# Cross-attention and FFN on one core: the last four slots of attention written out by themselves

## The chip, the cores and the metric

The kernel runs on one core of a Trainium2 chip. The metric is the device time of one execution in microseconds; times of before are the median of three runs. "Profile" is one more execution, recorded by the hardware profiler.

## The reference

With x of 2 x 2048 x 512, a context of 2 x 128 x 512 and a mask over the 128 keys:

```python
x = x + xattn(layernorm(x), ctx, ctx, mask)   # 16 heads of 32; q, k, v, o: x @ W.T + b; softmax over 128 keys
x = x + relu(layernorm(x) @ W1 + b1) @ W2 + b2   # 512 -> 2048 -> 512
```

All of it is float32.

## The kernel before

Every large product is made of three fp32r matmuls (`three`, L566 to L572: low by high, high by low, high by high), so each operand exists as a high and a low half; ScalarE or VectorE makes the high half, VectorE or GpSimd the low one.

**Attention** runs over 8 blocks of 512 tokens (4 tiles of 128). A block has 16 units, one for each head: a unit is a 128 x (4 tiles x 128 keys) piece of scores. The code of each engine is a loop over 16 slots u. In a slot, each engine does its own part for units at different stages:

- VectorE (DVE): `read_scores` reads the scores of units from their PSUM banks and takes the negated maxima (semaphore `maxed`; 8 instructions a unit, L1184), `invert` makes the reciprocals of the sums of the unit one slot back (L1173), and `late` empties banks that TensorE filled in the slot before: P.V to `oT_hi` and `oT_lo` (`oT_both`, L1113 and L1115), a turned tile of x, the sum of an output projection into `res` (`x2_sum`, L1107).
- ScalarE (ACT): `pT_out` copies the turned probabilities of the unit three slots back out of PSUM (L838), `exps` does the four exponentials of a unit with their sums (L845).
- GpSimd (POOL): `scale` multiplies a unit's exponentials by its reciprocals (L1384); between them `add_bias`, and `rstds`, which makes 1/sqrt of the variances of LayerNorm (L1365 and L1367).
- TensorE (PE): `scores` of four units at each fourth slot, pieces of the q and o projections (`STEPS`), `turn` (four transposes of unit u-3, L628), `x_turn` (four transposes of a normalised tile of x, L596), and `p_v` for a group c of four units (L637).

Transposes of both kinds and P.V go by turns to two PSUM banks, in the order of a list (`RING`): an entry may start when the entry two before it has been copied out.

In the **last block** the x tiles that are turned are already those of the FFN (`x_raw`): `normalise` (L1066) scales them, and the upper two quarters of the first FFN operand can be split early (`op_hi`, L903; `op_lo`, L1101). After the loops a piece written out by hand leads over to the FFN: the turns of the last three units, the last P.V, the second group of four x tiles through one bank (`x_turn_2`; `x_combined`, L1094 to L1097, empties it and forms differences; the next tile may be turned only when it is done), the output projection of the last block (`last_o`, four tiles of four steps of three matmuls), and the seven products of the first FFN panel (`product`). The first panel's q-th product waits for the q-th operand's low half. Operands 4 and 5 are differences that GpSimd makes (`combine`, L1427). The **FFN** then runs over 4 blocks of 1024 tokens and 8 panels of the hidden width in a one-level Strassen scheme: seven products give four partial tiles (`lift`, `join`, `h_hi_out`, `h_lo_out`), and `down` multiplies them with W2.

Every order is written out by hand; each engine does its list in order, and semaphores alone tie the lists together. Below, t9 is the turn of unit 9, x2 the turn of x tile 2.

Of the kernel before, what the change touches and what calls it, by code (L numbers as in the profile page):

```python
# [37 lines left out]
P = 128  # L38
B = 2
S = 2048  # L40
D = 512
KEYS = 128
# [30 lines left out]
X_SLOTS = {2: 0, 5: 1, 9: 2, 10: 3}  # L73
JOBS = [(slot, kind, which) for slot in range(UNITS) for kind, which, _, end in STEPS[slot] if end == KC]
# [16 lines left out]
OPERAND_HI_LAST = 12  # L91
OPERAND_LO_LAST = {13: 0, 14: 1}
N_PRO = 1

RING = []
for slot in range(UNITS):
    RING.append(("turn", slot - LAG))
    if slot in X_SLOTS:
        RING.append(("x", X_SLOTS[slot]))
    if slot in PV_SLOTS:  # L100
        RING.append(("pv", PV_SLOTS[slot] - (GROUPS if PV_SLOTS[slot] == GROUPS - 1 else 0)))
assert len(RING) % 2 == 0

# [21 lines left out]
class Block:  # L125


    def __init__(self, i, b, first=False, last=False):
        self.i, self.b, self.first, self.last = i, b, first, last
        self.batch = b % B  # L130

# [84 lines left out]
def build(nc, x, ctxT, mask, wqT, bq, wkT, bk, wvT, bv, woT, bo, w1, b1, w2, b2, x2_dram, out):  # L216
    ctx = ExitStack()
    with ctx:
# [348 lines left out]
        def _(pe):  # L567
# [31 lines left out]
            def ring(blk, kind, which):  # L599

                n = RING.index((kind, which))
                before, back = RING[n - 2], 0 if n >= 2 else 1
# [47 lines left out]
            pe.wait_ge(made, 1)  # L650


            for _ in range(WARM_UP):
                pe.transpose(S_BANK[3][:, 0:P], ident[:, :], ident[:, :])

            def k_product(c):

                for k in range(KC):
                    last = pe.matmul(K_BANK[c][:, 0:B * KEYS], wk_raw[:, k, c * P:(c + 1) * P], ctx_raw[:, k, :],
                                     start=(k == 0), stop=(k == KC - 1))  # L660
                last.then_inc(k_done, 1)

            for t in range(TILES):
                x_turn(X_BANK[t], t, t + 1)
            pe.wait_ge(in_k, 32)
            k_product(0)
            k_product(1)
            pe.wait_ge(x_out, TILES)
            k_product(2)
            pe.wait_ge(wq_ready, KC - 1)  # L670
            pe.wait_ge(wq_split, 2)
            job_steps(JOB_BANK[0], "q0", 0, 0, KC)
            pe.wait_ge(k_ready, 2)

            def attention(blk):
                for u in range(UNITS):
                    c, j = divmod(u, 4)
                    if j == 0:
                        if blk.first and c == 1:
                            pe.wait_ge(k_ready, GROUPS)  # L680
                        scores(blk, c)
                    for kind, which, k0, k1 in STEPS[u]:
                        if not blk.has(kind):
                            continue
                        if kind == "o":
                            pe.wait_ge(oT_ready, blk.at(GROUPS, k1 - GROUPS))
                            if k0 == 0 and blk.b == 1 and blk.prev().first:
                                pe.wait_ge(wo_step, 2 * KC)
                        if k0 == 0 and kind == "q0":
                            pe.wait_ge(x_out, blk.x_no(TILES - 1) + 1)  # L690
                        if k0 == 0:
                            q_count, o_count = blk.bank_free(kind, which)
                            wait(pe, q_out, q_count)
                            wait(pe, o_out, o_count)
                        job_steps(JOB_BANK[blk.bank(kind, which)], kind, which, k0, k1, blk)
                    if blk.first and KV_SLOTS.get(u) == "k":
                        k_product(3)
                    if blk.first and KV_SLOTS.get(u) == "v":
                        pe.wait_ge(in_v, 16)
                        v_product(0)  # L700
                        v_product(1)
                    if not (blk.first and u < LAG):
                        turn(blk, u)
                    if u in X_SLOTS:
                        t = X_SLOTS[u]
                        if blk.first and u == min(X_SLOTS):
                            pe.wait_ge(v_ready, B)
                        x_turn(ring(blk, "x", t), t, blk.x_no(t) + 1)
                    if blk.pv(u):
                        late_by = int(PV_SLOTS[u] == GROUPS - 1)  # L710
                        p_v(blk, PV_SLOTS[u], ring(blk, "pv", PV_SLOTS[u] - late_by * GROUPS), late_by)

            all_pairs(pe, attention)


# [848 lines left out]
```

## Time and profile before

| | |
|---|---|
| median of 3 runs | 1056.71 us (1056.41 to 1059.11) |
| the profiled execution's own time | 1057.45 us |
| its span, first to last instruction | 1055.7 us |
| TensorE busy | 1023.2 us, 97% |
| VectorE, ScalarE, GpSimd busy | 734.8, 580.1, 658.8 us |
| mean granted clock of TensorE | 0.992 |

The span and 1.75 us around it make the execution's own time. Busy TensorE time is not time at its peak: how long an instruction holds it depends on the granted clock too, which is 1.00 (2.4 GHz) or 0.50 (1.2 GHz), and a mean between them in a stretch that has both. The profile divides the span in 40 slices of 26.4 us; attention ends and the FFN begins in the 14th and 15th.

### The profile page before, as it was taken

How to read it: one execution, taken by the hardware profiler on the slowest of the kernel's cores; microseconds unless marked ns; L12 is line 12 of the kernel's file. 1: busy time of each engine (PE TensorE's matmuls, PEld its weight loads, DVE VectorE, ACT ScalarE, POOL GpSimd, SP SyncE). 2: the span in 40 equal slices, each digit the busy share in tenths (PEclk: the TensorE clock that was granted, in tenths of full speed). 3: DMA queues.
4: the chain of work that ended last, by engine and by line, in shares of the span. 5: the costliest groups of instructions: out<-in, count | busy, mean ns of one | idle time of the engine just before them, and what ended most of it. 6: DMA issues, size and time to landing. Idle time of an engine off the chain costs nothing.

```text
span 1055.7 us, 19003 instructions
## 1 busy us (share of the span) xinstructions
PE 1023.2 (97%) x5796; PEld 818.6 (78%) x5796; DVE 734.8 (70%) x2069; ACT 580.1 (55%) x1616; POOL 658.8 (62%) x586
## 2 busy tenths in 40 slices
PE   8889999999999689999999999999999999999998
PEld 7567777777777568888888888878888888888887
DVE  7668788788788777566697656777656769555544
ACT  3688988888899634443454443354344444444331
POOL 2475665666687577757497667566755659675630
PEclk9989999999999899999999999999999999999999
DMA  9112232222332224231145121117221114321102
GB/s 344 36 32 82 79 95 79 73 88 80 120 92 91 90 78 142 60 100 41 41 129 190 40 81 61 61 51 233 68 76 58 46 55 154 106 60 61 41 20 80
DMA packets 77970, 92.69 MB, mean 88 GB/s; under 512 B 5296, under 2 KB 42672, under 8 KB 77872
## 3 DMA queue, kind: packets, MB, share of 16 engines
q1 hardware_dynamic: 77440, 91.51, 27.2%
q8 instruction: 45, 0.74, 0.3%
q14 instruction: 53, 0.43, 0.1%
q10 hardware_dynamic: 432, 0.01, 0.0%
HBM read 74.72 MB, written 16.78 MB: 87 GB/s over the span
## 4 chain that ended last, share of the span: by engine, by line
PE 80%; DVE 6%; issue 6%; POOL 5%; ACT 2%; DMA 0%; POOLq 0%; DVEq 0%; ACTq 0%
PE bank L570 24%; PE bank L572 24%; PE bank L571 23%; POOL sc L1384 4%; PE bank L628 3%; PE bank L596 2%; PE bank L617 2%; ACT sc L845 2%; PE bank L637 2%; DVE sc L1184 1%; POOL res L1371 1%; DVE xn L1066 1%; PE bank L645 1%; DVE xT_lo L1078 1%; DVE stats L1056 0%
## 5 line engine op out<-in xcount | busy, mean ns | idle before, releaser
L1243 DVE TENSOR_TENSOR res<-bank,res 128x512 f32<-128x512 f32 x256 | 175.7, 688 | 158.8 <-PE bank L572 155.9
L1384 POOL TENSOR_TENSOR sc<-sc,row_inv 128x512 f32<-128x512 f32 x128 | 140.9, 1102 | 117.9 <-DVE row_inv L1173 117.4
L929 ACT ACTIVATE part<-bank,b_col 128x512 f32<-128x512 f32 x128 | 88.1, 688 | 211.8 <-PE bank L572 211.7
L845 ACT ACTIVATE sc<-sc,neg_max 128x128 f32<-128x128 f32 x512 | 198.3, 394 | 5.3 <-DVE neg_max L1184 5.3
L570 PE MATMUL bank<-w_hi,h_lo 128*128 128x512 f32 x512 | 199.7, 390 | 1.5 <-DVE res L1243 1.5
L572 PE MATMUL bank<-w_hi,h_hi 128*128 128x512 f32 x512 | 199.4, 389 | 0.0
L571 PE MATMUL bank<-w_lo,h_hi 128*128 128x512 f32 x512 | 199.2, 389 | 0.0
L570 PE MATMUL bank<-op_hi,a_lo 128*128 128x512 f32 x448 | 177.8, 397 | 2.4 <-DVE op_lo L1101 2.2
L572 PE MATMUL bank<-op_hi,a_hi 128*128 128x512 f32 x448 | 175.3, 391 | 0.0
L571 PE MATMUL bank<-op_lo,a_hi 128*128 128x512 f32 x448 | 175.2, 391 | 0.0
L1413 POOL TENSOR_TENSOR a_lo<-a_raw,a_hi 128x512 fp32r<-128x512 f32 x64 | 74.3, 1166 | 141.3 <-ACT a_hi L882 141.2
L943 ACT ACTIVATE h_hi<-part 128x512 fp32r<-128x512 f32 x128 | 80.9, 632 | 145.7 <-DVE part L1220 143.0
L1227 DVE SCALAR_TENSOR_TENSOR h_lo<-part,h_hi 128x512 fp32r<-128x512 f32 x128 | 114.0, 890 | 9.7 <-ACT h_hi L943 7.9
L1184 DVE CUSTOM_DVE_ANT_0 sc<-bank,mask_bias 128x128 f32<-128x128 f32 x512 | 114.9, 285 | 3.0 <-PE bank L617 2.6
L570 PEld LDWEIGHTS bank<-w_hi,h_lo 128*128 128x128 f32 x512 | 96.1, 188 | 22.7 <-DVE res L1243 1.9
L571 PEld LDWEIGHTS bank<-w_lo,h_hi 128*128 128x128 f32 x512 | 96.1, 188 | 20.0
L572 PEld LDWEIGHTS bank<-w_hi,h_hi 128*128 128x128 f32 x512 | 96.1, 188 | 20.0
L1220 DVE TENSOR_TENSOR part<-bank,part 128x512 f32<-128x512 f32 x96 | 66.1, 689 | 56.6 <-ACT part L929 41.3
L838 ACT ACTIVATE pT<-bank 128x512 f32<-128x512 f32 x128 | 75.7, 592 | 50.2 <-PE bank L628 49.9
L1419 POOL TENSOR_TENSOR w_lo<-w_raw,w_hi 128x512 fp32r<-128x512 f32 x64 | 95.2, 1489 | 11.2 <-ACT w_hi L955 11.2
L570 PEld LDWEIGHTS bank<-op_hi,a_lo 128*128 128x128 f32 x448 | 84.4, 188 | 20.3 <-DVE op_lo L1101 3.2
L845 ACT ACTIVATION_READ_ACCUMULATOR sc<-sc,neg_max 128x1 f32 x512 | 99.0, 193 | 0.0
(80 smaller groups left out, 1865.8 us busy)
## 6 DMA issues: line engine op xcount, KB each, us to landing
a_raw<-in_w SPq DMA_DIRECT2D x64, 256.0 KB, 3.2
w_raw<-in_w SPq DMA_DIRECT2D x32, 512.0 KB, 3.5
xn<-in_x SPq DMA_DIRECT2D x32, 256.0 KB, 2.7
res<-in_x SPq DMA_DIRECT2D x32, 256.0 KB, 2.7
x_between<-res SPq DMA_DIRECT2D x32, 256.0 KB, 2.1
xn<-x_between SPq DMA_DIRECT2D x32, 256.0 KB, 3.4
res<-x_between SPq DMA_DIRECT2D x32, 256.0 KB, 3.8
out<-res SPq DMA_DIRECT2D x32, 256.0 KB, 2.6
```

Of the source, the lines that this page charges most:

```text
L570: pe.matmul(out_ap, a_lo, b_hi, start=start, stop=False, skip_group_check=goes_on)
L571: pe.matmul(out_ap, a_hi, b_lo, start=False, stop=False, skip_group_check=goes_on)
L572: return pe.matmul(out_ap, a_hi, b_hi, start=False, stop=stop, skip_group_check=goes_on)
L838: act.activation(pT[:, c % 2, j, :], RING_BANK[RING.index(("turn", slot - LAG)) % 2][:, :], ACT.Copy).then_inc(pT_ready, 1)
L845: last = act.activation(sc[:, n, t, :], sc[:, n, t, :], ACT.Exp, bias=neg_max[:, n, t:t + 1], scale=-1.0, accum_out=row_sum[:, n, t:t + 1])
L929: act.activation(part[k][:], UP_BANK[X][:, :], ACT.Relu if k == 3 else ACT.Identity, bias=b1_col[:, m:m + 1]).then_inc(lifted, 1)
L943: act.activation(h_hi[p % 2][:, place, :], part[held][:], ACT.Copy if k == 2 else ACT.Relu).then_inc(h_hi_done, 1)
L1184: last = dve.tensor_tensor_reduce(sc[:, u % DEPTH, t, :], S_BANK[j][:, t * KEYS:(t + 1) * KEYS], mask_bias[:, blk.b, t, :], -1.0, 3.4e38, ...
L1227: dve.scalar_tensor_tensor(h_lo[p % 2][:, place, :], part[held][:], 0.0, h_hi[p % 2][:, place, :].bitcast(F32), ALU.max, ALU.subtract).the ...
L1243: dve.tensor_tensor(res_of(t), ACC_BANK[t % 4][:, :], res_of(t), ALU.add).then_inc(added, 1)
L1384: pool.tensor_tensor(sc[:, n], sc[:, n], row_inv[:, n, :].unsqueeze(2).to_broadcast([P, 4, KEYS]), ALU.mult).then_inc(scaled, 1)
L1419: pool.tensor_tensor(w2_lo[p % 2][:, m], w2_raw[:, m], w2_hi[p % 2][:, m].bitcast(F32), ALU.subtract).then_inc(w2_ready, 1)
```

## The change

The loop over slots ends after slot 11 in the last block, and slots 12 to 15 and the lead-over are one list, written out for each engine. Within the last block the operand turns of x move from slots 9 and 10 to 6 and 8 (with them the order of the ring, statistics, `normalise`, biases, and `rstds` from slot 13 to 11), and the first FFN operand is split after slots 10 and 11 instead of 12 to 14. No instruction is added or taken away; one semaphore wait is added (`lift` of the first panel waits for the last maxima).

```diff
+X_LAST = {2: 0, 5: 1, 6: 2, 8: 3}
-STATS_LAST = {5: 0, 9: 1, 11: 2, 12: 3}
-RSTD_SLOT, RSTD_LAST = 15, 13
+STATS_LAST = {5: 0, 7: 1, 9: 2, 11: 3}
+RSTD_SLOT, RSTD_LAST = 15, 11
-APPLY_LAST = {15: (0, 1)}
+APPLY_LAST = {1: 0, 3: 1, 5: 2, 7: 3}
+BIAS_LAST = {1: 0, 5: 1, 9: 2, 10: 3}
-OPERAND_HI_LAST = 12
-OPERAND_LO_LAST = {13: 0, 14: 1}
+OPERAND_HI_LAST = 10
+OPERAND_LO_LAST = 11
+LAST_SLOTS = UNITS - TILES
...
+RING_LAST = ring_order(LAST_SLOTS, X_LAST) + [("turn", u) for u in range(LAST_SLOTS - LAG, LAST_SLOTS)] + [
+    ("pv", GROUPS - 2)] + [("turn", u) for u in range(LAST_SLOTS, UNITS)] + [("pv", GROUPS - 1)]
...
-            end = Block(PAIRS, 0)
-            turn(end, 0)
-            pe.wait_ge(maxed, UNITS * NB)
-            x_turn_2(0, 1, 0)
-            turn(end, 1)
-            product(0, 0, 0)
-            turn(end, 2)
-            x_turn_2(0, 1, 1)
-            product(0, 0, 1)
-            x_turn_2(0, 1, 2)
...
+            scores(last, GROUPS - 1)
+            projections(last, 12)
+            turn(last, 12)
+            turn(last, 13)
+            projections(last, 14)
+            turn(last, 14)
+            projections(last, 15)
+            p_v(last, GROUPS - 2, ring(last, "pv", GROUPS - 2))
+            pe.wait_ge(maxed, UNITS * NB)
+            product(0, 0, 0)
+            x_turn_2(0, 1, 0)
+            turn(last, 15)
+            x_turn_2(0, 1, 1)
+            turn(last, 16)
+            product(0, 0, 1)
+            x_turn_2(0, 1, 2)
             last_o(0, 0, KC - 1)
+            turn(last, 17)
             x_turn_2(0, 1, 3)
             last_o(1, 0, KC - 1)
-            p_v(end, GROUPS - 1, RING_BANK[RING.index(("pv", -1)) % 2], late_by=1)
+            turn(last, 18)
+            p_v(last, GROUPS - 1, ring(last, "pv", GROUPS - 1))
             last_o(0, KC - 1, KC)
             last_o(1, KC - 1, KC)
             last_o(2, 0, KC)
             product(0, 0, 2)
             product(0, 0, 3)
+            last_o(3, 0, KC)
             product(0, 0, 4)
-            last_o(3, 0, KC)
             product(0, 0, 5)
...
+                if isinstance(g, int) and g == 0 and k == 0:
+                    act.wait_ge(maxed, UNITS * NB)
...
+            late(last, 11)
+            invert(last, 11)
+            read_scores(last, 12)
+            read_scores(last, 13)
+            late(last, 12)
+            read_scores(last, 14)
+            invert(last, 12)
+            read_scores(last, 15)
+            normalise(0, NB + 2)
+            normalise(1, NB + 2)
+            invert(last, 13)
             normalise(2, NB + 2)
+            oT_both(last, last, GROUPS - 2)
+            invert(last, 14)
...
             add_bias(1, 16 * NB, bo_row)
             panel_lo(0, 1, 0)
+            w2_lo_out(0, 0, 0)
+            w2_lo_out(0, 0, 1)
             combine(0, 0, 0)
             combine(0, 0, 1)
-            add_bias(2, 16 * NB, bo_row)
             combine(0, 1, 0)
             combine(0, 1, 1)
-            w2_lo_out(0, 0, 0)
-            w2_lo_out(0, 0, 1)
+            add_bias(2, 16 * NB, bo_row)
```

`turn(last, s)` is given the slot, so `turn(last, 15)` turns unit 12. On TensorE, from the last P.V but one (`pT,v_sb`) to the second product (`op_hi_90`), where `ident,sc` is a turn of a unit, `ident,xn` one of an x tile of the second group and `op_hi_89` belongs to the first product, before:

```order
L628 MATMUL bank<-ident,sc 128x128 x4
L637 MATMUL bank<-pT,v_sb 32x512 x4
L628 MATMUL bank<-ident,sc 128x128 x4
L596 MATMUL bank<-ident,xn 128x128 x4
L628 MATMUL bank<-ident,sc 128x128 x4
...
L572 MATMUL bank<-op_hi_89,a_hi_71 128x512
L628 MATMUL bank<-ident,sc 128x128 x4
L596 MATMUL bank<-ident,xn 128x128 x4
L570 MATMUL bank<-op_hi_90,a_lo_72 128x512
```

and now, from the same P.V:

```order
L656 MATMUL bank<-pT,v_sb 32x512 x4
L589 MATMUL bank<-op_hi_89,a_lo_72 128x512
...
L591 MATMUL bank<-op_hi_89,a_hi_71 128x512
L615 MATMUL bank<-ident,xn 128x128 x4
L647 MATMUL bank<-ident,sc 128x128 x4
L615 MATMUL bank<-ident,xn 128x128 x4
L647 MATMUL bank<-ident,sc 128x128 x4
L589 MATMUL bank<-op_hi_90,a_lo_72 128x512
```

P.V and the first product now stand ahead of the turns of units 12 and 13, and both of those stand between x turns. On VectorE, from the last reciprocal ahead of the normalised tiles to the third emptied x tile (`t_67` is the last write of `x_combined`), before:

```order
L1101 TENSOR_TENSOR op_lo_97<-x_raw,op_hi_90 128x1024
L1173 RECIPROCAL row_inv<-row_sum 128x4
L1066 TENSOR_SCALAR xn<-xn,mean_var,rstd 128x512 x2
L1173 RECIPROCAL row_inv<-row_sum 128x4
L1066 TENSOR_SCALAR xn<-xn,mean_var,rstd 128x512 x2
L1094 TENSOR_TENSOR x_raw<-bank,x_raw 128x2x128
L1095 COPY x_raw<-bank 128x2x128
L1097 TENSOR_TENSOR t_67<-bank,x_raw 128x2x128
L1113 CAST oT_hi<-bank 128x512
```

and now, behind the maxima of units 12 to 15:

```order
L1107 TENSOR_SCALAR xn<-xn,mean_var,rstd 128x512 x2
L1214 RECIPROCAL row_inv<-row_sum 128x4
L1107 TENSOR_SCALAR xn<-xn,mean_var,rstd 128x512
L1153 CAST oT_hi<-bank 128x512
L1155 TENSOR_TENSOR oT_lo<-bank,oT_hi 128x512
L1214 RECIPROCAL row_inv<-row_sum 128x4
L1148 TENSOR_TENSOR res<-bank,res 128x512
L1107 TENSOR_SCALAR xn<-xn,mean_var,rstd 128x512
L1135 TENSOR_TENSOR x_raw<-bank,x_raw 128x2x128
L1136 COPY x_raw<-bank 128x2x128
L1138 TENSOR_TENSOR t_67<-bank,x_raw 128x2x128
L1142 TENSOR_TENSOR op_lo_97<-x_raw,op_hi_90 128x1024
```

The low half `op_lo_97` went behind the first emptied x tile, and P.V of group 2, two reciprocals and a sum went in among the `normalise` instructions.

## Rows read from the trace of the kernel before

**Rows 1.** The profile's page: the span, and TensorE's granted clock in 40 slices

```profile
span 1055.7 us, 19003 instructions
...
PEclk9989999999999899999999999999999999999999
```

**Rows 2.** Windows: busy us of each engine, granted clock, DMA share, GB/s

```profile
354.00:358.00 4.00, 2.15 (x17) 1.01 (x16) 2.89 (x4) 2.82 (x12) 3.73 (x4) 1.00 0.02 7
358.00:362.00 4.00, 0.00 (x0) 0.00 (x0) 3.97 (x9) 0.03 (x1) 3.75 (x3) 0.72 0.00 0
386.00:390.00 4.00, 3.77 (x11) 2.99 (x12) 4.00 (x4) 0.69 (x1) 4.00 (x3) 0.64 0.42 131
```

**Rows 3.** TensorE's waits, 349 to 396 us: total, times, longest

```profile
PE bank L628 <- DVE oT_lo L1115: 4.3, 1, 4.3
PE bank L628 <- POOL sc L1384: 3.8, 3, 1.7
PE bank L570 <- DVE op_lo L1101: 2.2, 1, 2.2
```

**Rows 4.** TensorE's waits from 395 us to the end

```profile
PE bank L570 <- DVE res L1243: 1.5, 1, 1.5
```

**Rows 5.** Timeline of TensorE: start, us, line, tiles, [idle before]

```profile
338.97 0.60 PE L628 MATMUL bank<-ident,sc 128*128 128x128 f32 x4
...
362.93 0.78 PE L570 MATMUL bank<-op_hi,a_lo 128*128 128x512 f32 x1
...
365.63 1.06 PE L628 MATMUL bank<-ident,sc 128*128 128x128 f32 x4
...
366.90 0.48 PE L570 MATMUL bank<-op_hi,a_lo 128*128 128x512 f32 x1
...
368.38 0.61 PE L596 MATMUL bank<-ident,xn 128*128 128x128 f32 x4
368.74 0.47 PE L570 MATMUL bank<-wo_hi,oT_lo 128*128 128x512 f32 x1
...
373.50 1.06 PE L637 MATMUL bank<-pT,v_sb 128*32 128x512 f32 x8
376.11 0.50 PE L570 MATMUL bank<-wo_hi,oT_lo 128*128 128x512 f32 x1 [1.54 <-DVE oT_lo L1115]
...
395.16 0.39 PE L570 MATMUL bank<-op_hi,a_lo 128*128 128x512 f32 x1
```

**Rows 6.** Timeline of ScalarE

```profile
339.85 0.59 ACT L838 ACTIVATE pT<-bank 128x512 f32<-128x512 f32 x1
...
355.77 0.39 ACT L845 ACTIVATE sc<-sc,neg_max 128x128 f32<-128x128 f32 x1
```

**Rows 7.** Timeline of VectorE, up to the first combined turn

```profile
345.14 0.69 DVE L1113 CAST oT_hi<-bank 128x512 fp32r<-128x512 f32 x1 [0.59 <-PE bank L637]
...
353.27 1.19 DVE L1101 TENSOR_TENSOR op_lo<-x_raw,op_hi 128x1024 fp32r<-128x1024 f32 x1
...
355.65 2.44 DVE L1066 TENSOR_SCALAR xn<-xn,mean_var,rstd 128x512 f32<-128x512 f32 x2 [1.11 <-POOL rstd L1367]
...
358.10 1.69 DVE L1066 TENSOR_SCALAR xn<-xn,mean_var,rstd 128x512 f32<-128x512 f32 x2
359.71 0.41 DVE L1094 TENSOR_TENSOR x_raw<-bank,x_raw 128x256 f32<-128x256 f32 x1
```

**Rows 8.** Timeline of VectorE, the operands' low halves

```profile
377.72 2.32 DVE L1101 TENSOR_TENSOR op_lo<-t,op_hi 128x1024 fp32r<-128x1024 f32 x1
...
380.56 1.71 DVE L1101 TENSOR_TENSOR op_lo<-x_raw,op_hi 128x1024 fp32r<-128x1024 f32 x1
```

**Rows 9.** Timeline of GpSimd

```profile
353.27 1.24 POOL L1365 TENSOR_TENSOR rstd<-mean_var,eps 128x4 f32<-128x4 f32 x1
...
355.58 2.22 POOL L1384 TENSOR_TENSOR sc<-sc,row_inv 128x512 f32<-128x512 f32 x2
...
372.70 2.52 POOL L1427 TENSOR_TENSOR x_raw<-t,x_raw 128x512 f32<-128x512 f32 x2 [3.49 <-DVE t L1097]
```

More of the change, by code:

```diff
@@ L130, in __init__, with slots, x_slots, ring @@
         self.batch = b % B
+    def slots(self):
+        return LAST_SLOTS if self.last else UNITS
+    def x_slots(self):
+        return X_LAST if self.last else X_SLOTS
+    def ring(self, kind, which):
+        return (RING_LAST if self.last else RING).index((kind, which))
     def prev(self):
@@ L599, in ring @@
             def ring(blk, kind, which):
-                n = RING.index((kind, which))
-                before, back = RING[n - 2], 0 if n >= 2 else 1
+                n = blk.ring(kind, which)
+                before, back = (RING_LAST if blk.last and n >= 2 else RING)[n - 2], 0 if n >= 2 else 1
                 if before[0] == "turn":
@@ L647, in v_product @@
                 last.then_inc(v_done, 1)
[L650 to L711, printed above, removed]
@@ L742, in product, with k_product @@
                 last.then_inc(product_done, 1)
+            pe.wait_ge(made, 1)
+            for _ in range(WARM_UP):
+                pe.transpose(S_BANK[3][:, 0:P], ident[:, :], ident[:, :])
+            def k_product(c):
+                for k in range(KC):
+                    last = pe.matmul(K_BANK[c][:, 0:B * KEYS], wk_raw[:, k, c * P:(c + 1) * P], ctx_raw[:, k, :],
+                                     start=(k == 0), stop=(k == KC - 1))
+                last.then_inc(k_done, 1)
+            for t in range(TILES):
+                x_turn(X_BANK[t], t, t + 1)
@@ new lines, in attention @@
+            def attention(blk):
+                for u in range(blk.slots()):
+                    c, j = divmod(u, 4)
+                    if j == 0:
+                        if blk.first and c == 1:
+                            pe.wait_ge(k_ready, GROUPS)
+                        scores(blk, c)
+                    projections(blk, u)
+                    if blk.first and KV_SLOTS.get(u) == "k":
+                        k_product(3)
+                    if blk.first and KV_SLOTS.get(u) == "v":
+                        pe.wait_ge(in_v, 16)
+                        v_product(0)
+                        v_product(1)
+                    if not (blk.first and u < LAG):
+                        turn(blk, u)
+                    if u in blk.x_slots():
+                        t = blk.x_slots()[u]
+                        if blk.first and u == min(X_SLOTS):
+                            pe.wait_ge(v_ready, B)
+                        x_turn(ring(blk, "x", t), t, blk.x_no(t) + 1)
+                    if blk.pv(u):
+                        late_by = int(PV_SLOTS[u] == GROUPS - 1)
+                        p_v(blk, PV_SLOTS[u], ring(blk, "pv", PV_SLOTS[u] - late_by * GROUPS), late_by)
@@ L744, in down @@
+            all_pairs(pe, attention)
             def down(n, p, t):
@@ L905, in attention @@
             def attention(blk):
-                for u in range(UNITS):
-                    if blk.last and u == OPERAND_HI_LAST:
-                        operand_hi_out(0, 0)
-                        operand_hi_out(0, 1)
+                for u in range(blk.slots()):
                     if not (blk.first and u < LAG):
@@ L912, in attention @@
                     exps(blk, u)
+                    if blk.last and u == OPERAND_HI_LAST:
+                        operand_hi_out(0, 0)
                     if blk.before_last() and u in PANEL_0_ACT:
@@ L1189, in attention @@
             def attention(blk):
-                for u in range(UNITS):
+                for u in range(blk.slots()):
                     c, j = divmod(u, 4)
@@ L1442, in attention @@
             def attention(blk):
-                for u in range(UNITS):
+                for u in range(blk.slots()):
                     if not (blk.first and u == 0):
@@ L1474, in attention @@
                         pool.wait_ge(in_rows, 32)
-                    if u in BIAS_SLOTS and not blk.first:
-                        add_bias(BIAS_SLOTS[u], blk.at(16), bo_row)
+                    bias_of = (BIAS_LAST if blk.last else BIAS_SLOTS).get(u)
+                    if bias_of is not None and not blk.first:
+                        add_bias(bias_of, blk.at(16), bo_row)
             all_pairs(pool, attention)
-            scale(*Block(PAIRS, 0).unit(-1))
+            for u in range(LAST_SLOTS - 1, UNITS):
+                scale(blocks_last[1], u)
             def add_bias_2(n, t):
```

113 lines of the change are left out of this document (74 added, 39 removed).

## The prediction, as recorded before the run

> **What bounds the kernel now.** I read the span and the clock in slices first [rows 1]: TensorE's clock is full but for slices 3 and 14 to 16, so something idles it where attention hands over to the FFN. Its waits behind that place are 1.5 us in all [rows 4]: the FFN is bound by TensorE alone, and an FFN that begins sooner by some time ends the kernel sooner by as much. From 349 to 396 us TensorE waits 4.3 us once for the low half of P.V, three times, 3.8 us together, for a scaled unit, and 2.2 us for an operand's low half [rows 3], and 1.54 us for the last P.V [rows 5]: 11.8 us. The windows show the largest hole, 358 to 362 us without a matmul, while VectorE is busy for 3.97 of the 4 us; the clock has fallen to a mean of 0.72 there, and again to 0.64 at 386 to 390 us [rows 2]. At the half clock the first product lasts from 362.93 to 365.63, 2.7 us; the second, at the full one, from 366.90 to 368.38, 1.48 us with a pause of 0.1 [rows 5]. The two falls cost some 2 and 1.5 us. So this stretch loses about 15 us, and TensorE is the follower in it: the chain runs over ScalarE's exponentials and then over VectorE.
>
> **The change, part by part,** in the clock of this trace. TensorE does the same work, so the sum is the new start of the FFN's second panel against 395.16 [rows 5].
>
> *The x turns two slots sooner.* A turn of x takes 0.36 us to the next matmul [rows 5], 0.45 with the pause ahead of it. Two stand in slots 6 and 8 that were in 9 and 10, so t6 begins at 338.97 + 0.9 = 339.87 instead of 338.97 [rows 5]. It is behind them in its queue, and ScalarE waits for it: its copy of unit 6 starts at 340.5 instead of 339.85 [rows 6]. VectorE does the same work in slots 5 to 9, earlier or later by up to 0.8 us, with ScalarE's sums as its latest need; nothing there waits for it. Behind slot 10 TensorE's order has caught up. Cost so far: 0.65 us on ScalarE. SyncE's queue gains: the reloads of xn wait for these turns, and the residuals behind them too.
>
> *The exponentials.* From unit 6's copy to the end of the last exponential there were 16.2 us (339.85 to 355.77, and 0.3 for its last part) [rows 6], nearly all work. One copy of 0.5 us (unit 12) now comes behind them, and about 0.2 of small waits go: 340.5 + 16.2 - 0.7 gives 356.0 to 356.3. The exponentials end as before, so the gain must come after them or beside them.
>
> *VectorE's row of maxima.* The operand's low half now stands ahead of P.V of group 1. It waits for a high half that ScalarE makes at 344.65 to 345.6, and takes 1.19 us [rows 7]: P.V begins at 346.8 instead of 345.14 [rows 7]. Four units' maxima of 0.84 us (four pairs of instructions, 0.21 us a pair), a sum of 0.6 and two reciprocals of 0.1 follow: all maxima are in at 352.4. Queued behind the low half are the maxima of unit 12: they come at 349.1, when ScalarE is ready for them; cover 0.1 us at most. GpSimd's 1/sqrt (2.3 us from its first instruction to the next scale [rows 9]) now stands ahead of scale 11, which ends at 350.4. That holds t11 and nothing more, since ScalarE copies it at 352.7.
>
> *To the first combined tile.* Maxima 352.4; three `normalise`, which took 1.2 us each beside a running scale (2.44 for two) and 0.8 partly beside one (1.69 for two) [rows 7]. I take 2.3 for three; alone 1.3, all beside one 3.6. Then P.V 1.3, sum and two reciprocals 0.8, the fourth `normalise` 0.75: 357.5 against 359.71 [rows 7]. P.V of group 2 (TensorE at 353.3, behind the copy of unit 11) and the first product (354.3 to 355.8) are ready by then. **2.2 us gained.**
>
> *To the last P.V.* Before, 373.50 - 359.71 = 13.8 us [rows 5, 7]. Now: combined tile 1.0 (358.5), second x turn and t13 meanwhile; low half 1.15 (POOL rests, as in the 1.19 row), so product 2 from 359.7, 1.4; x turn 0.45; nine matmuls 2.1; t14 and x turn 0.8; nine matmuls 2.1; t15 0.5 and ScalarE's copy 0.6: 367.65, that is 10.15 us. **3.65 us more.** What went: the 4.3 us wait for P.V's low half, and with it the half clock. The two ring banks are free in time, since t12 to t15 now follow each other with x turns or matmuls between.
>
> *To the second panel.* Last P.V to its first use 2.6 us (373.50 to 376.11 [rows 5]): 370.25. Before, 19.05 us follow to 395.16 [rows 5]. TensorE's own work there is 60 matmuls at 0.23 (1.4 us a product), 13.9 us; VectorE's is longer. Its last combined tile now comes behind that P.V: 1.0, sum 0.6 to 371.9; high half of operand 2 ready at 372.3; then low halves 2, 3, 4, 5, 6 with three sums of 0.6, two joins of 0.6 and one `h_lo`. Low halves took 2.32 and 1.71 beside GpSimd [rows 8], 1.19 alone [rows 7]. GpSimd is busy to about 384 here, so 2.3 once and 1.7 for three more and `h_lo`, 1.9 for one: 14.0, to 386.3, and the last product 1.45: 387.8. That is 17.5 us. **1.5 us more.** The third output tile's matmuls no longer stand between products 4 and 5, which were cover for a `lift` of 0.7 us: hidden now by VectorE's lateness, 0.7 us if VectorE were early. `w2_lo` stands ahead of `combine` on GpSimd, so the latter begins near 372.2 instead of at 371.3; its two pairs of 2.52 us [rows 9] feed operands 4 and 5, wanted at 377.4 and 381.4, ready at 375.8 and 379.0: hidden. The bias for the third sum stands behind them: 378.5, wanted at 379.05.
>
> The sum: 2.2 + 3.65 + 1.5 = 7.35 us. I take off 0.35 for sequencer pauses that I don't see: **7.0 us**. The profiled execution's own time was 1057.45 us, 0.74 above the median 1056.71; what is around the span stays. So 1050.4 for it, **1049.7 us** against the median. Bounds of the uncertain terms: `normalise` alone and low halves at 1.19 give 1.0 and 2.5 more, though TensorE's own 13.9 us allow only some 2 of the latter: 10 us gained; `normalise` all beside a scale and low halves at 2.3 take 1.3 and 2.4: 3.3 us gained.
>
> Two engines share an access to memory here: a low half took 1.19 us alone and 2.32 beside GpSimd [rows 7, 8]. The Trainium skill (SBUF — State Buffer, the parts on the shared port) says that a VectorE instruction with two SBUF inputs and a GpSimd instruction that reads SBUF exclude each other, the later one blocked to the end of the first. By that rule the low halves could be near 2.4 each, where one row here has 1.71; it gives the second rival below.
>
> **The rivals.**
>
> - *The clock falls once more.* TensorE still rests 1.9 us at 356.7 to 358.6 and 1.1 before it, and 1.5 after the last P.V. For it: in 386 to 390 it fell after a rest of 2.2 us [rows 2, 3]. Against: the 1.54 us rest was not followed by a fall [rows 5]. At half clock the second product costs 1.2 us more and stands on the path: gain 5.7, 1051.0 us. Chance 0.25.
> - *VectorE is held by GpSimd at every step.* Four low halves and `h_lo` at 2.3 instead of 1.7: 2.4 us more, and up to 1.3 in `normalise`: gain 3.3 to 4.6, 1052.1 to 1053.4. Against: 1.71 in the same surroundings [rows 8]. Chance 0.1.
> - *The early stretch slips.* The high half ahead of slot 11 puts VectorE's low half, P.V and maxima of unit 12 in one chain without slack. Each 1 us that it is later than worked out moves the last exponential and all behind it by 0.9. Four us would leave 3, no difference to be told: 1053.5 to 1056. For it: cover is 0.1 us; against: all its durations are rows. Chance 0.06.
> - *Slower: the clock stays down.* If it fell in the rest at 356.7 and stayed, each matmul of 512 columns would cost 0.2 us more (2.7 against 1.4 for six [rows 5]). The 7 us are used up after 35 matmuls; 80 follow before the second panel: 9 us slower than forecast, 1058 to 1060. It decides from one fall of over 7 us on a path without cover. Here the falls ended after about 4 us [rows 2, 5]. Chance 0.04.
> - *It does nothing*: VectorE's total is unchanged, and if TensorE's holes only moved, 1056.7. Against: 4.3 us of wait have a named cause, P.V emptied behind `normalise`, and it is now ahead. Chance 0.03.
>
> **How the numbers follow.** The forecast (gain 6 to 9) has 0.52. A measurement of this kernel tells about 0.3%, 3.2 us, from no change. Faster: 0.52, 0.25 and most of the second rival, 0.86. Same 0.09, slower 0.05. The range reaches from the forecast's quick side, 9.5 us, to the second rival's worst: 1047.2 to 1053.4.
>
> **What would show it.** In the trace after: last maximum near 352.4, last exponential at 356; combined tile at 357.5; no single TensorE wait above 2.3 us; last P.V near 367.7; second panel's first matmul near 387.8; VectorE without a rest from there back to 372; clock 1.00 from 359 to 367. I am wrong if ScalarE's exponentials end after 357, if the clock is 0.50 there, or if the wait for a P.V low half comes back.

## The result and the profile after

| | before | after |
|---|---|---|
| median beside each other | 1056.57 us (1055.11 to 1060.21) | 1053.04 us, 15 runs (1051.1 to 1054.81) |
| ratio | | 0.9961, 95% interval 0.9952 to 0.997 |
| own time of the profiled execution | 1057.45 us | 1051.59 us |
| its span | 1055.7 us | 1049.8 us |

The kernel became faster by 0.4%, 4.1 us by the ratio (3.2 to 5.1), 3.5 by the two medians; forecast were 7.0. The median lies inside the range given and 3.3 us above the forecast. A gain of 4.1 us is less than the forecast's own 6 to 9; it is the number of the second rival (3.3 to 4.6), whose mechanism did not come: the low halves took 1.70 to 1.84 us, not 2.3.

The new clocks of the page:

```profile
span 1049.8 us, 19005 instructions
...
PEclk9989999999999999999999999999999999999999
```

The 8 of slice 14 in [rows 1] is a 9 now; only slice 3, far ahead of the change, still has one. TensorE, VectorE, ScalarE and GpSimd have the same numbers of instructions in both pages. To compare all kernels I use one yardstick. S is the start of the last block's second group of scores, which nothing in the change moves: 325.20 us before, 325.05 after. From it I count to P.V of group 2, to the last P.V, and to the first matmul with W2 of the first panel ("the stretch"). What is behind that is the same FFN: 657.7 to 659.2 us in all profiles, the 1.5 us of [rows 4] being there in some and not in others. S itself lies between 324.29 and 326.78 us in the profiles, with the same code ahead of it, so times of two kernels are compared from S. The stretch is 71.34 us before and 66.75 after: 4.6 us gained, which agrees with the interval; the other 1.2 us of the two spans are that difference behind it.

TensorE's waits, 330 to 392 us: total, times, longest.

```profile
PE bank L589 <- DVE op_lo L1142: 2.3, 1, 2.3
PE bank L656 <- ACT pT L869: 2.0, 2, 1.2
PE bank L615 <- DVE t L1138: 1.6, 1, 1.6
PE bank L589 <- DVE oT_lo L1155: 1.5, 1, 1.5
PE bank L647 <- DVE oT_lo L1155: 1.3, 1, 1.3
```

The wait of 4.3 us and the three for scaled units [rows 3] are gone. New ones of 1.3 us ahead of t11, 1.24 ahead of P.V of group 2 and 1.56 ahead of the second x turn stand in their place, and 2.3 us for an operand's low half remain. The windows show where the clock went (busy us of each engine, granted clock, DMA share, GB/s):

```profile
354.00:358.00 4.00, 3.52 (x22) 2.17 (x22) 3.27 (x8) 3.38 (x18) 2.29 (x2) 1.00 0.28 70
358.00:362.00 4.00, 2.65 (x15) 2.10 (x16) 3.46 (x9) 1.57 (x3) 1.44 (x2) 1.00 0.54 167
...
386.00:390.00 4.00, 3.86 (x11) 2.56 (x11) 3.19 (x4) 1.43 (x3) 3.03 (x2) 0.58 0.72 210
```

The fall at 358 to 362 (0.72 in [rows 2]) is gone, the one at 386 to 390 is not. TensorE's timeline has the steps of the prediction: t11, P.V of group 2, the first product and the x turn behind it, the second x turn, the last P.V, its first use, the last product, the second panel.

```profile
349.06 0.66 PE L647 MATMUL bank<-ident,sc 128*128 128x128 f32 x4 [1.30 <-DVE oT_lo L1155]
...
354.24 1.06 PE L656 MATMUL bank<-pT,v_sb 128*32 128x512 f32 x8 [1.24 <-ACT pT L869]
355.23 0.50 PE L589 MATMUL bank<-op_hi,a_lo 128*128 128x512 f32 x1
...
356.72 0.60 PE L615 MATMUL bank<-ident,xn 128*128 128x128 f32 x4
...
359.32 0.66 PE L615 MATMUL bank<-ident,xn 128*128 128x128 f32 x4 [1.56 <-DVE t L1138]
...
368.77 1.06 PE L656 MATMUL bank<-pT,v_sb 128*32 128x512 f32 x8 [0.78 <-ACT pT L869]
371.36 0.50 PE L589 MATMUL bank<-wo_hi,oT_lo 128*128 128x512 f32 x1 [1.53 <-DVE oT_lo L1155]
385.74 0.64 PE L589 MATMUL bank<-op_hi,a_lo 128*128 128x512 f32 x1 [2.34 <-DVE op_lo L1142]
...
390.43 0.40 PE L589 MATMUL bank<-op_hi,a_lo 128*128 128x512 f32 x1
```

The last P.V comes 4.73 us sooner than before (373.50 in [rows 5]). From its first use to the second panel there are 19.07 us, against 19.05 before: behind the last P.V nothing was gained. All waits of TensorE in the stretch together went from 11.88 to 8.91 us, 3.0 of the 4.6 us. Most of the other 1.6 is the half clock that is gone: the first product takes 1.49 us (355.23 to 356.72) instead of 2.7 [rows 5]. No run puts P.V of group 2 back behind the `normalise` and the turns; that its new place brought this is read from the two traces and not isolated. ScalarE: the copy of unit 6, the one wait for maxima, the last exponential.

```profile
340.70 0.60 ACT L869 ACTIVATE pT<-bank 128x512 f32<-128x512 f32 x1
...
349.94 0.40 ACT L876 ACTIVATE sc<-sc,neg_max 128x128 f32<-128x128 f32 x1 [0.69 <-DVE neg_max L1225]
...
356.69 0.39 ACT L876 ACTIVATE sc<-sc,neg_max 128x128 f32<-128x128 f32 x1
```

VectorE: the first low half, three `normalise`, P.V of group 2, the first combined tile, and then its list behind the last P.V, down to the low half of the last operand.

```profile
345.84 1.84 DVE L1142 TENSOR_TENSOR op_lo<-x_raw,op_hi 128x1024 fp32r<-128x1024 f32 x1 [0.61 <-ACT op_hi L934]
...
353.02 1.12 DVE L1107 TENSOR_SCALAR xn<-xn,mean_var,rstd 128x512 f32<-128x512 f32 x2
...
354.15 0.51 DVE L1107 TENSOR_SCALAR xn<-xn,mean_var,rstd 128x512 f32<-128x512 f32 x1
355.36 0.69 DVE L1153 CAST oT_hi<-bank 128x512 fp32r<-128x512 f32 x1 [0.70 <-PE bank L656]
...
358.19 0.41 DVE L1135 TENSOR_TENSOR x_raw<-bank,x_raw 128x256 f32<-128x256 f32 x1
...
373.49 1.84 DVE L1142 TENSOR_TENSOR op_lo<-t,op_hi 128x1024 fp32r<-128x1024 f32 x1 [0.44 <-ACT op_hi L934]
375.26 0.68 DVE L1148 TENSOR_TENSOR res<-bank,res 128x512 f32<-128x512 f32 x1
375.86 1.71 DVE L1142 TENSOR_TENSOR op_lo<-x_raw,op_hi 128x1024 fp32r<-128x1024 f32 x1
377.49 0.68 DVE L1258 TENSOR_TENSOR part<-bank,part 128x512 f32<-128x512 f32 x1
378.09 1.72 DVE L1142 TENSOR_TENSOR op_lo<-x_raw,op_hi 128x1024 fp32r<-128x1024 f32 x1
382.32 0.69 DVE L1148 TENSOR_TENSOR res<-bank,res 128x512 f32<-128x512 f32 x1 [2.51 <-POOL res L1424]
382.93 1.09 DVE L1265 SCALAR_TENSOR_TENSOR h_lo<-part,h_hi 128x512 fp32r<-128x512 f32 x1
383.94 1.74 DVE L1142 TENSOR_TENSOR op_lo<-x_raw,op_hi 128x1024 fp32r<-128x1024 f32 x1
385.61 0.68 DVE L1148 TENSOR_TENSOR res<-bank,res 128x512 f32<-128x512 f32 x1
386.20 1.70 DVE L1142 TENSOR_TENSOR op_lo<-x_raw,op_hi 128x1024 fp32r<-128x1024 f32 x1
```

GpSimd: scale 10, the two pairs of `combine`, and the biases behind them.

```profile
346.54 2.03 POOL L1437 TENSOR_TENSOR sc<-sc,row_inv 128x512 f32<-128x512 f32 x1
...
372.97 3.51 POOL L1480 TENSOR_TENSOR x_raw<-t,x_raw 128x512 f32<-128x512 f32 x2
376.45 4.51 POOL L1480 TENSOR_TENSOR x_raw<-x_raw,t 128x512 f32<-128x512 f32 x2
380.92 2.55 POOL L1424 TENSOR_TENSOR res<-res,bo_row 128x512 f32<-128x512 f32 x2
```

Read the last two fences together. VectorE rests 2.51 us in the middle of its chain, for the third bias. That bias stood behind `combine`, whose two pairs took 8.0 us from start to end; a pair took 2.52 before [rows 9]. Three low halves ran beside them here, and 8.0 is twice 2.52 and 1.0 for each low half. TensorE then waits 2.34 us and the clock falls.

### The profile page after: what moved, and what is told of

Read it like the earlier page. It is cut to its first block, busy times and chain, and to the rows that moved or that the text cites. A ratio compares the mean times of both kernels' runs of the same rounds, so it can differ in the third digit from the quotient of the medians.

```text
span 1049.8 us, 19005 instructions
## 1 busy us (share of the span) xinstructions
PE 1022.5 (97%) x5796; PEld 817.5 (78%) x5796; DVE 730.3 (70%) x2069; ACT 580.3 (55%) x1616; POOL 655.7 (62%) x586
## 4 chain that ended last, share of the span: by engine, by line
PE 85%; DVE 7%; ACT 4%; issue 2%; POOL 1%; DMA 0%; SPq 0%; DVEq 0%; ACTq 0%; POOLq 0%
PE bank L589 25%; PE bank L591 25%; PE bank L590 24%; PE bank L647 3%; ACT sc L876 3%; PE bank L615 2%; PE bank L636 2%; PE bank L656 2%; DVE sc L1225 2%; DVE xT_lo L1119 1%; POOL x_raw L1480 1%; DVE oT_hi L1153 1%; DVE xn L1107 1%; PE bank L664 1%; ACT pT L869 1%
```

## The experiments

**Theory A** after this first comparison: 1.1 us were lost because the first low half runs beside scale 10 (1.84 us instead of 1.19), and the rest behind the last P.V, because the bias stands behind a `combine` that the low halves stretch. The rivals, that the x turns, the fourth output tile or GpSimd's order as a whole account for it, are in the expectations. All ratios are against the kernel before on the same chip, which took 1056.57 us beside after and 1057.16 to 1057.65 us beside the others; each median is of 6 to 15 runs. The first three columns are us from S in the profiled execution; the fourth is the sum of TensorE's waits within the stretch.

| kernel | P.V group 2 | last P.V | stretch | TensorE's rests | median us | ratio (95%) |
|---|---|---|---|---|---|---|
| before | 28.81 | 48.30 | 71.34 | 11.88 | 1056.57 | 1 |
| after | 29.19 | 43.72 | 66.75 | 8.91 | 1053.04 | 0.9961 (0.9952 to 0.997) |
| e8_after_again | 29.17 | 43.72 | 66.79 | 9.08 | 1052.69 | 0.9965 (0.9948 to 0.9982) |
| e1_bias_first | 29.20 | 43.75 | 65.18 | 8.27 | 1051.71 | 0.994 (0.9925 to 0.9955) |
| e2_pool_order_before | 29.18 | 43.72 | 69.97 | 12.59 | 1055.8 | 0.9984 (0.9972 to 0.9996) |
| e3_low_half_later | 28.36 | 44.70 | 67.97 | 8.80 | 1054.06 | 0.9968 (0.9953 to 0.9983) |
| e4_x_turns_late | 29.32 | 43.85 | 66.72 | 9.25 | 1052.23 | 0.9951 (0.9933 to 0.9969) |
| e7_last_tile_behind | 29.18 | 43.74 | 66.46 | 9.90 | 1052.76 | 0.9957 (0.9942 to 0.9971) |
| e5_combine_early | 29.21 | 43.76 | 64.05 | 7.43 | 1049.57 | 0.9926 (0.9908 to 0.9943) |
| e6_product_in_rest | 28.39 | 44.74 | 62.60 | 5.25 | 1047.89 | 0.9911 (0.9893 to 0.993) |
| e9_product_alone | 29.18 | 43.73 | 61.60 | 5.89 | 1046.98 | 0.9903 (0.9886 to 0.9921) |
| e10_combined_first | 28.37 | 42.31 | 60.14 | 4.22 | 1046.35 | 0.9896 (0.988 to 0.9912) |

**The same kernel again.**

> The changed kernel once more, unaltered, beside the others. It shows how far the stretch of 66.75 us and the rest of the span (658.0 us behind it) vary from one execution to another. Theory A: the stretch is fixed by the order and stays within 0.3 us, unless the granted clock falls at another place, which costs 1 to 1.5 us; the FFN behind it varies by the 1.5 us of one wait. Rival (the gain seen in one profile was luck): the stretch itself varies by 2 us or more.

The stretch came out at 66.79 us against 66.75, with the same waits and the clock down at the same place (0.63 in 386 to 390). So differences of a few tenths between stretches can be read as long as the clock falls at the same places. How often it falls differs between executions of one kernel: the twelve executions of e8 took 1050.91 to 1058.56 us, and the two slowest have the lowest mean clock, 0.990, the others 0.993 to 0.997. A part of a difference that comes from a fall of the clock, about 1 us each below, is known for the profiled executions alone.

**The biases first.**

```diff
+            add_bias(2, 16 * NB, bo_row)
+            add_bias(3, 16 * NB, bo_row)
             panel_lo(0, 1, 0)
...
             combine(0, 1, 1)
-            add_bias(2, 16 * NB, bo_row)
-            add_bias(3, 16 * NB, bo_row)
```

> GpSimd adds the biases of the third and fourth output tile right behind the first two, where it rested 5.1 us in the changed kernel, and not behind the four pieces of combine. Theory A (the missing gain was lost because the third output sum waits 2.5 us for a bias that stands behind combine, and all low halves queue behind it): VectorE's 2.51 us rest at 379.8 is gone; the low half of operand 5 then waits for its high half to 382.1 and no longer, so the second panel starts at 388.4 to 389 instead of 390.43, 1.5 to 2 us sooner, and the whole is 1.5 to 2 us faster than the changed kernel (about 1051.2). Rival B (GpSimd and VectorE share an access to memory, and combine, stretched from 5.1 to 8.0 us, is itself the limit): the rest only moves to the low half of operand 5, gain below 0.5 us.

VectorE's rest of 2.51 us went, and the stretch fell by 1.57 us: Theory A's second half is shown. Of the 2.51 us, 0.66 came back as a wait for operand 5's high half, and 0.5 in its low half, which took 2.28 us instead of 1.74:

```profile
383.85 2.28 DVE L1142 TENSOR_TENSOR op_lo<-x_raw,op_hi 128x1024 fp32r<-128x1024 f32 x1 [0.66 <-ACT op_hi L934]
```

`combine` took the same 8.0 us, so its stretching isn't a matter of the biases. TensorE's largest wait behind the last P.V's low half was now 0.9 us, but the clock fell earlier, behind the rest at the last P.V, where after had kept it (a window with the columns of those above):

```profile
372.00:376.00 4.00, 2.92 (x7) 2.30 (x8) 3.22 (x7) 2.94 (x4) 4.00 (x5) 0.61 0.00 0
```

**GpSimd's order as before.**

```diff
             panel_lo(0, 1, 0)
-            w2_lo_out(0, 0, 0)
-            w2_lo_out(0, 0, 1)
             combine(0, 0, 0)
             combine(0, 0, 1)
+            add_bias(2, 16 * NB, bo_row)
             combine(0, 1, 0)
             combine(0, 1, 1)
-            add_bias(2, 16 * NB, bo_row)
+            w2_lo_out(0, 0, 0)
+            w2_lo_out(0, 0, 1)
             add_bias(3, 16 * NB, bo_row)
```

> GpSimd's order behind the first panel's low half as it was before the change: combine, the third bias, combine, both low halves of W2, the fourth bias. Theory A: the third sum no longer waits, but the fourth bias now ends near 387 and the fourth sum waits 1.5 us for it: the second panel starts within 0.7 us of the changed kernel's 390.43. Rival B: combine starts 0.7 us sooner and both of its pairs are stretched as before, the same. Rival C (moving W2's low halves ahead was the mistake): the second panel starts 1.5 us or more sooner.

It cost 3.22 us, far more than expected, and took most of the change's gain back. The third bias came in time, but it stood between the two pairs of `combine`, the second of which ended 1.1 us later than in after, counted from S. The high halves of operands 5 and 6 were late on ScalarE, and so was the `lift` behind them in its list, for which TensorE rested 1.95 us. The fourth bias stood behind `w2_lo`; VectorE rested for it, and TensorE waited for VectorE (VectorE's row, then TensorE's):

```profile
387.54 0.69 DVE L1148 TENSOR_TENSOR res<-bank,res 128x512 f32<-128x512 f32 x1 [2.47 <-POOL res L1424]
```

```profile
391.17 0.47 PE L589 MATMUL bank<-op_hi,a_lo 128*128 128x512 f32 x1 [4.07 <-DVE part L1258]
```

So the place of the biases and of `w2_lo` in GpSimd's queue is no detail of the new order: with the old one all other parts of the change are worth 1.4 of the 4.6 us.

**The first low half behind two units' maxima.**

```diff
-                    if blk.last and u == OPERAND_LO_LAST:
-                        operand_lo_out(0, 0)
...
             read_scores(last, 13)
+            operand_lo_out(0, 0)
             late(last, 12)
```

> The first operand's low half (1.84 us beside a scale) stands on VectorE behind the maxima of units 12 and 13 instead of ahead of P.V of group 1. Theory A (it delays the maxima of unit 12, for which ScalarE waits 0.69 us, and everything behind the exponentials moves by that): the wait of ScalarE is gone, the last exponential ends at 356.4 instead of 357.1, the last P.V starts at 368.1 instead of 368.77, and the second panel starts 0.6 to 0.8 us sooner. Rival (the chain runs over normalise and P.V of group 2, which have their own slack): less than 0.3 us.

Away from the scales it took 1.22 us and stretched none of them, and P.V of group 2 came 0.83 us sooner, as Theory A's first half says. The gain was lost in this profile: behind the rest at the second x turn the clock fell, product 1 ran at half of it, and the last P.V came 0.98 us later than in after. By the ratios the two kernels can't be told apart (0.9968 and 0.9961). VectorE's row and the window:

```profile
351.45 1.22 DVE L1142 TENSOR_TENSOR op_lo<-x_raw,op_hi 128x1024 fp32r<-128x1024 f32 x1
```

```profile
358.00:366.00 8.00, 6.19 (x29) 4.88 (x27) 5.36 (x13) 1.85 (x4) 4.54 (x4) 0.79 0.40 132
```

TensorE's rests at that place are 1.4 and 1.8 us here, 1.24 and 1.56 in after, where the clock stayed. What lets it fall in the one and not in the other isn't settled by these runs.

**The x turns back in slots 9 and 10.**

```diff
-X_LAST = {2: 0, 5: 1, 6: 2, 8: 3}
-STATS_LAST = {5: 0, 7: 1, 9: 2, 11: 3}
-APPLY_LAST = {1: 0, 3: 1, 5: 2, 7: 3}
+X_LAST = {2: 0, 5: 1, 9: 2, 10: 3}
+STATS_LAST = {5: 0, 9: 1, 10: 2, 11: 3}
+APPLY_LAST = {1: 0, 3: 1, 6: 2, 7: 3}
```

> The x turns of the last block go back to slots 9 and 10, with normalise of tile 2 in slot 6 and the statistics of tiles 1 to 3 in slots 9, 10 and 11; all else is the changed kernel. Theory A (the early turns cost ScalarE 0.65 us and give only that the reloaded tiles are there in slot 11): unit 6 is copied at 339.9 instead of 340.7, VectorE waits 1 to 1.5 us in slot 11 for the reloaded tile, and the second panel starts within 0.7 us of the changed kernel's, either way. Rival (they are what makes the written-out end possible): 1.5 us or more later.

66.72 us: no difference. Counted from S, unit 6 was copied 1 us sooner, and ScalarE then waited 1.30 us for maxima instead of 0.69. VectorE's wait for the reloaded tile was 0.46 us, not 1 to 1.5. Moving the x turns neither gains nor costs.

**The fourth output tile behind the product.**

```diff
-            last_o(3, 0, KC)
             product(0, 0, 4)
+            last_o(3, 0, KC)
```

> The changed kernel with the fourth output tile's twelve matmuls behind the fifth product again, where they stood before. Theory A (TensorE has time there, VectorE's low halves of operands 5 and 6 decide): the stretch takes 66.75 us within 0.5. Rival (taking this cover away from between the products cost the expected gain): 1 us or more less.

66.46 us, 0.3 less, as Theory A expected, but by two changes that cancel: TensorE's waits grew by 1.0 us, to 9.90, and the clock, at 0.58 there in after, stayed up:

```profile
386.00:390.00 4.00, 1.66 (x6) 1.05 (x6) 4.00 (x4) 0.00 (x0) 4.00 (x3) 1.00 0.53 164
```

With both in the sum, the order there hardly counts while VectorE is late.

**`combine` and operand 2 out of the chain.** The low half of operand 2 goes ahead of the last P.V, where VectorE had rested 6 us, its high half ahead of the last copy on ScalarE, and GpSimd does all biases and `combine` ahead of `panel_lo` and `w2_lo`.

```diff
             pT_out(last, 17)
+            operand_hi_out(0, 2)
...
-            oT_both(last, last, GROUPS - 1)
             x_combined(0, 1, 3)
-            last_sum(0)
             operand_lo_out(0, 2)
+            oT_both(last, last, GROUPS - 1)
+            last_sum(0)
             last_sum(1)
```

> Three moves into rests of the changed kernel: VectorE empties the last x tile and splits operand 2 ahead of the last P.V, where it rested 6.2 us; ScalarE makes that operand's high half ahead of its last copy of a unit; GpSimd does the third and fourth bias and the four pieces of combine ahead of the low halves of the second panel and of W2. Counted from the last block's second group of scores to the first product with W2, where the changed kernel took 66.75 us. Theory A (the stretch behind the last P.V is bound by VectorE's list, which is lengthened by the wait for the bias and by combine and the low halves holding each other): the four pieces of combine take 5.1 us and not 8.0, no rest for a bias or for operands 4 and 5, 62.5 to 63.5 us, so 3 to 4 us faster than the changed kernel. Rival (only the bias counts, combine's length is hidden): as with the bias alone, 65.2 us.

64.05 us, 2.7 less than after, where 3.3 to 4.3 were expected. The four pieces of `combine` took 6.0 us and not 5.1, and the clock fell in 372 to 376 us (0.58) as in e1: the first nine matmuls behind the last P.V's low half took 3.6 us there, 2.6 in after. GpSimd's two pairs, and VectorE's low half beside the first:

```profile
368.21 3.52 POOL L1480 TENSOR_TENSOR x_raw<-t,x_raw 128x512 f32<-128x512 f32 x2
371.69 2.51 POOL L1480 TENSOR_TENSOR x_raw<-x_raw,t 128x512 f32<-128x512 f32 x2
```

```profile
369.32 1.27 DVE L1142 TENSOR_TENSOR op_lo<-t,op_hi 128x1024 fp32r<-128x1024 f32 x1 [1.19 <-ACT op_hi L934]
```

The count holds: one low half beside a pair adds 1.0 us to it (3.52), none adds nothing (2.51), two add 2.0 (4.51 in after). The low half itself took 1.27 us, hardly more than away from GpSimd: here nearly the whole price fell on GpSimd.

**A product in the rest behind the last P.V.** Both on top of e5: in e6 with the later low half of e3 as well, in e9 alone.

```diff
             p_v(last, GROUPS - 1, ring(last, "pv", GROUPS - 1))
+            product(0, 0, 2)
             last_o(0, KC - 1, KC)
             last_o(1, KC - 1, KC)
             last_o(2, 0, KC)
-            product(0, 0, 2)
```

> As the kernel with combine early, and the third product stands on TensorE behind the last P.V, in the 1.5 us rest, and the first operand's low half behind the maxima of units 12 and 13. Theory A: 1.4 us for the product and 0.7 for the exponentials less: 60.5 to 61.5 us for the stretch that took 66.75. Rival (VectorE's list is the bound, the product only moves a rest; or the clock falls in the rest of 1.8 us behind the first product, as in the run with only the low half moved): 62 us or more.

> e5_combine_early with one edit more: product 2 directly behind the last P.V, ahead of the output projection's last pieces. The first operand's low half stays ahead of P.V of group 1, as in after. It splits the 1.45 us that e6_product_in_rest has over e5_combine_early (stretch 62.60 against 64.05 us). Theory A: all of it is this product, which fills the 1.5 us in which TensorE waits for the last P.V's low half; the later low half gives nothing, as in e3_low_half_later, where the clock fell and took the 0.8 us back. Expected: stretch 62.4 to 62.9, last P.V at +43.7, no wait for oT_lo behind it, granted clock full in 358 to 366. Rival: the low half's 0.8 us counts and the product only changes places: stretch 63.2 to 64.0.

e6 gave 62.60 us, with the clock at 0.79 in 358 to 366 as in e3. e9 gave 61.60, below what was expected: TensorE's 1.5 us of rest is filled, and the clock, which had fallen behind it in e5, is at 1.00 throughout:

```profile
358.00:366.00 8.00, 6.40 (x40) 5.17 (x39) 5.73 (x14) 2.15 (x5) 5.29 (x5) 1.00 0.52 164
366.00:374.00 8.00, 7.22 (x40) 4.82 (x38) 4.15 (x7) 6.41 (x9) 7.88 (x7) 1.00 0.13 33
374.00:382.00 8.00, 7.89 (x35) 6.32 (x35) 8.00 (x9) 3.57 (x5) 8.00 (x5) 1.00 0.39 131
```

In these profiles the product is worth 2.45 us over e5: 1.5 of rest, and 0.9 that the half clock had cost. By the ratios it is 2.4 us, with intervals that still overlap. e6, with the later low half, is 1.0 us longer than e9, and its clock fell; by the ratios (0.9911 and 0.9903) the two can't be told apart.

**The first combined tile ahead of the sum,** on top of e6.

```diff
             invert(last, 14)
-            x2_sum(last.job("o", TILES - 1), JOB_BANK[last.bank("o", TILES - 1)], TILES - 1, TILES * (NB - 1))
-            normalise(3, NB + 2)
             x_combined(0, 1, 0)
             operand_lo_out(0, 1)
             invert(last, 15)
+            x2_sum(last.job("o", TILES - 1), JOB_BANK[last.bank("o", TILES - 1)], TILES - 1, TILES * (NB - 1))
             x_combined(0, 1, 1)
+            normalise(3, NB + 2)
             x_combined(0, 1, 2)
```

> e6_product_in_rest with VectorE's list changed at one place: the first combined tile and operand 1's low half stand directly behind P.V of group 2 (oT_hi, oT_lo), and the output projection's sum and the fourth normalise behind them instead of ahead. The same instructions. In e6_product_in_rest TensorE rests 1.43 us ahead of that P.V and 1.75 us behind product 0, and the clock fell to a mean of 0.79 in 358 to 366. The sum and the normalise took 1.4 us there (357.21 to 358.62). Theory A: the second rest shortens by 1.4 us to about 0.4, and with it goes the fall, which cost six matmuls of product 1 some 0.2 us each and the turns behind them as much: last P.V 2.0 to 3.0 us sooner than e6_product_in_rest's +44.74, stretch 59.9 to 61.2, clock 0.95 or more in 358 to 366. Rival: the fall has to do with the first rest and not with the second: clock still near 0.8, stretch 61.2 to 61.8. Second rival: the late sum holds the job bank for the output projection's first tile, or ScalarE's exponentials set the last P.V: stretch 62 to 63, with a TensorE wait for res or sc of over 1 us.

60.14 us, and the last P.V 2.43 us sooner than in e6, both inside what was expected. The rest behind product 0 is 0.7 us, and the clock stays:

```profile
358.00:366.00 8.00, 7.96 (x44) 6.36 (x44) 5.73 (x13) 2.30 (x4) 6.73 (x6) 1.00 0.50 170
```

This version has the lowest median, 1046.35 us beside 1057.46 of before, and a stretch 6.6 us shorter than after's. Its median and that of e9 are too near to rank the two; their stretches differ by 1.46 us. The fall in e3 and e6 went when the second of two rests shrank from 1.8 to 0.7 us while the first kept its 1.4, in one profile of each.

## Why the prediction was right and wrong

**Right.** The bound, and where the gain lies: with P.V of group 2 ahead of the `normalise` and the turns, the 4.3 us wait and the clock's fall behind it are gone, and the clock was 1.00 from 358 to 366. TensorE's largest wait is 2.34 us, about the 2.3 that it named. From the combined tile to the last P.V it forecast 10.15 us and 10.58 came. The x turns' own price was near: unit 6 was copied at 340.70 (forecast 340.5), and e4 shows that nothing is got back by moving them back.

**Mis-sized, the first low half.** "It takes 1.19 us" was the wrong row. Here it stood beside scale 10 and took 1.84, and the scale 2.03 (1.04 in its neighbours). Its cover, named as 0.1 us, was gone: P.V emptied at 347.60 instead of 346.8, ScalarE waited 0.69 us for maxima, its last exponential ended at 357.1 instead of 356.0 to 356.3. That is behind the 357 that the prediction had named as a sign of being wrong, and it is the mechanism of the rival "the early stretch slips", at a quarter of the size it was given. It runs through: P.V of group 2 at 354.24 for 353.3, combined tile 358.19 for 357.5, last P.V 368.77 for 367.65. Some 0.7 of these 1.1 us had come by the combined tile; the other 0.4 is the longer way from there. e3 shows the slip as far as P.V of group 2. That the last P.V would come sooner too, neither e3 nor e6 shows, since the clock fell in both; only e10 has that, with one more edit.

The right rows were in the trace of before. The low half of 1.19 us at 353.27 was not alone, as the prediction has it: a 1/sqrt instruction of 128x4 began at the same time and took 1.24 us [rows 9], where the median of its 16 is 0.20. And the first operand's own low half, the one that the change moves, stood beside a scale there too (VectorE's row, then GpSimd's):

```profile
350.71 1.70 DVE L1101 TENSOR_TENSOR op_lo<-x_raw,op_hi 128x1024 fp32r<-128x1024 f32 x1
```

```profile
351.28 2.03 POOL L1384 TENSOR_TENSOR sc<-sc,row_inv 128x512 f32<-128x512 f32 x1
```

**Wrong, "its two pairs of 2.52 us ... hidden" and "the bias for the third sum 378.5, wanted at 379.05".** The prediction slowed VectorE's low halves for GpSimd, and left GpSimd's time as it was when alone. Both pay. `combine` took 8.0 us instead of 5.04, the bias was ready at about 382.3, and VectorE's chain, counted without a rest, got one of 2.51 us. e1 took away the wait and 1.57 us went; e2 put the third bias between the pairs and the fourth behind `w2_lo`, and 3.22 us came. The margin of 0.55 us beside two stretched pairs should have been a rival with a price of its own.

The Trainium skill (SBUF — State Buffer, the section on who interferes with whom and the summary of rules) says that of a VectorE instruction with two SBUF inputs and a GpSimd instruction that reads SBUF the one that issues second waits for the end of the first. The trace agrees if it is applied to both engines: a low half beside `combine` lasts 1.71 us instead of 1.22, and each adds 1.0 us to GpSimd's pair. The prediction had used that rule on VectorE's side alone.

**Errors that offset each other.** That the miss is no larger is luck in two places. Behind the last P.V the 14.0 us for VectorE's list had low halves of up to 2.3 us, an `h_lo` of 1.7 and two joins; the trace has 1.70 to 1.84, 1.09 and one join ahead of the last low half. From 373.49 to 387.90 there are 14.4 us, 2.51 of rest and only 11.9 of work: 2.1 us priced too high hid most of the rest. Ahead of the combined tile, three `normalise` took 1.6 us instead of 2.3, and P.V of group 2, "ready by then", was not: VectorE rested 0.70 us for it.

**The clock.** The rival "the clock falls once more" placed it at the second product, where it stayed up. It fell at 386 to 390 (0.58) behind the 2.34 us that TensorE waited as a consequence of VectorE's rest; before it had fallen there too (0.64), and the prediction had priced the last product at the full clock, 1.45 us. From the end of the last low half to the second panel 2.5 us passed. The prediction's "slices 14 to 16" is a misreading as well: the page has an 8 in slices 3 and 14 alone, and the fall at 386 to 390 hides in a 9.

The second panel began at 390.43 instead of 387.8, 2.6 us late: 1.1 up to the last P.V, 0.5 by VectorE's list, in which the rest is set off as above, and the remaining 1.0 behind the last low half, where TensorE ran product 5 at the half clock. That makes 4.7 of the 7.35 us worked out, and the stretch shows 4.6.

## What to carry to other kernels

When VectorE and GpSimd both work from SBUF, slow down both in the sum: count how many long VectorE instructions with two SBUF inputs lie beside a GpSimd piece, add nearly the length of each to it (here 1.0 us for one of 1.2), and only then compare with the time its result is wanted. Look for a row of the same pair of instructions side by side; a row that looks undisturbed may have its price on the other engine. In an engine's queue put the small results that others wait for (the bias of 1.3 us) ahead of the long pieces, into a rest. Put work that is ready into TensorE's short rests: a rest of 1.5 us was worth 2.45 in the profiles when a product filled it, since the clock stayed up too.

## What the runs showed of the hardware

- A `tensor_tensor` of 128x1024 with both inputs in SBUF takes 1.21 to 1.22 us on VectorE with GpSimd at rest; beside GpSimd it takes 1.27 (e5) to 1.84, and up to 2.3. A GpSimd `tensor_tensor` of 128x512 goes from 1.04 to 2.03 (scale) and a pair from 2.52 to 3.52 and 4.51, by 1.0 us for each low half beside it, in after and e5 alike.
- TensorE's clock fell to its half level behind rests far shorter than I had expected: 1.4 and 1.8 us in e3 and e6 (0.79 over 358 to 366), and 1.5 us in e1 and e5 (0.61 and 0.58 over 372 to 376). The rests of e1 and e5 up to there are, to 0.02 us, those of after, e8, e2 and e7, where none of them was followed by a fall. So one short rest may or may not cost the clock, about 1 us each time, and these runs don't show what decides it.
